# Writing the shifted image inside the feed-forward phase instead of in a phase of its own

### Which function is being tuned?

```python
for i, shift in enumerate((0, SHIFT)):          # SHIFT = 7 // 2
    t = _swin_block(t, p, shift, rpi, amask)

def _swin_block(x, p, shift, rpi, amask):
    h = _layernorm(x, p['n1g'], p['n1b']).reshape(B, H, W, C)
    if shift > 0:
        h = jnp.roll(h, (-shift, -shift), axis=(1, 2))
    ...                                         # window attention -> o
    if shift > 0:
        h = jnp.roll(h, (shift, shift), axis=(1, 2))
    x = shortcut + h.reshape(B, H * W, C)
    y = _layernorm(x, p['n2g'], p['n2b'])
    y = jax.nn.gelu(y @ p['w1'].T + p['b1'], approximate=False)
    return x + y @ p['w2'].T + p['b2']
```

### What was edited?

The roll phase goes. In the first feed-forward phase VectorE, behind each strip's addition, waits for that addition and makes its three copies of the strip into XN; the text columns are copied at the head of the phase. GpSimd, which had no work in this phase, makes its three copies of a strip once the addition of the next strip is done (for the last strip of a pair, once its own is done, since its rows come from the pair's first strip). The copies are the same, written out 32 times instead of in a loop. XN's old strip has been read by TensorE before the addition of that strip is released. The second feed-forward phase stays as it was.

```diff
                 mlp_phase(nc, keep, l)
                 if l == 0:
-                    roll_phase(nc, keep)
                     keep["X"], keep["XN"] = keep["XA"], keep["XB"]
...
+    S = WIN // 2
+
+    def rolled(copy, u, carry):
+
+        s = u % STRIPS
+        views = lambda t, n: t[:, unit_at(n):unit_at(n) + UTOK].rearrange("p (w r c) -> p w r c", w=STRIPS, r=WIN)
+        src, dst = views(X, u - s + (s + carry) % STRIPS), views(XN, u)
+        rd, rs = (slice(0, WIN - S), slice(S, WIN)) if carry == 0 else (slice(WIN - S, WIN), slice(0, S))
+        copy(dst[:, :, rd, 0:WIN - S], src[:, :, rs, S:WIN])
+        copy(dst[:, 0:STRIPS - 1, rd, WIN - S:WIN], src[:, 1:STRIPS, rs, 0:S])
+        copy(dst[:, STRIPS - 1, rd, WIN - S:WIN], src[:, 0, rs, 0:S])
...
         @block.vector
         def _(dve):
+            if l == 0:
+                for pair in range(PAIRS):
+                    at = pair * TOK + SIDE * SIDE
+                    nc.vector.tensor_copy(XN[:, at:at + TXT], X[:, at:at + TXT])
             for u in range(UNITS):
                 dve.wait_ge(pe_y, u + 1)
                 at = X[:, unit_at(u):unit_at(u) + UTOK]
                 nc.vector.scalar_tensor_tensor(at, ps_y[u % 2][:, 0:UTOK], w(f"b2{l}"), at, ALU.add, ALU.add).then_inc(dve_y, 1)
-def roll_phase(nc, keep):
...
+                if l == 0:
+                    dve.wait_ge(dve_y, u + 1)
+                    rolled(nc.vector.tensor_copy, u, 0)
+
+        if l == 0:
+            @block.gpsimd
+            def _(pool):
+                for u in range(UNITS):
+                    pool.wait_ge(dve_y, u + 2 if u % STRIPS < STRIPS - 1 else u + 1)
+                    rolled(nc.gpsimd.tensor_copy, u, 1)
```

### What does the profiler show before the change?

One profiled execution on the slowest core, in us unless ns is written; L12 is line 12 of the kernel. 1 busy time (PEld: TensorE's weight loads), 2 busy tenths in 40 slices (PEclk: granted clock), 3 DMA queues, 4 the chain that ended last, 5 costly groups with the idle time before them and its releaser, 6 DMA issues.

```text
span 3900.4 us, 95853 instructions
## 1 busy us (share of the span) xinstructions
PE 3699.5 (95%) x30726; PEld 2421.7 (62%) x30726; DVE 2585.5 (66%) x5501; ACT 2222.9 (57%) x4879; POOL 823.4 (21%) x1358
## 2 busy tenths in 40 slices
PE   8799999895999998989999999999999999999998
PEld 3366666533666664347777777777677777767765
DVE  2399999726999995256666666666566666666563
ACT  3366666563666665645555555555555555555554
POOL 0155555404555552210000000000000000000000
PEclk9799999997999999989999999999999999999999
DMA  1000000000000000000000000000000000000000
GB/s 55 1 1 0 0 0 0 0 1 1 0 0 0 0 0 1 1 1 3 3 4 3 3 3 4 3 3 3 5 3 3 3 3 4 3 3 3 4 3 4
DMA packets 28213, 13.21 MB, mean 3 GB/s; under 512 B 27728, under 2 KB 27792, under 8 KB 27920
## 3 DMA queue, kind: packets, MB, share of 16 engines
q1 hardware_dynamic: 28112, 11.92, 1.2%
HBM read 5.42 MB, written 6.49 MB: 3 GB/s over the span
## 4 chain that ended last, share of the span: by engine, by line
PE 55%; DVE 1%; issue 0%; ACT 0%; DVEq 0%; ACTq 0%
PE gl_ps L1338 15%; PE gl_ps L1328 10%; PE gl_ps L1313 8%; PE gl_ps L1329 7%; PE gl_ps L1394 2%; PE gl_ps L1389 1%; PE gl_ps L1387 1%; PE gl_ps L1388 1%; PE gl_ps L1362 1%; PE gl_ps L1402 1%; PE gl_ps L1372 1%; PE gl_ps L1367 1%; PE gl_ps L1360 1%; PE gl_ps L1319 1%; PE gl_ps L1378 1%; PE gl_ps L1397 1%
## 5 line engine op out<-in xcount | busy, mean ns | idle before, releaser
L1562 DVE TENSOR_REDUCE gl_mp<-gl_ps 128x1 f32<-128x396 f32 x1728 | 945.1, 566 | 702.0 <-PE gl_ps L1313 695.3
L1467 ACT ACTIVATE gl_p<-gl_ps 128x352 f32<-128x352 f32 (+1 forms) x1800 | 823.0, 462 | 573.9 <-PE gl_ps L1329 531.5
L1328 PE MATMUL gl_ps<-gl_qh,yhl 128*128 128x352 f32 (+1 forms) x1800 | 708.6, 394 | 4.7 <-issue 3.0
L1338 PE MATMUL gl_ps<-gl_p,yn 128*64 128x352 f32 x3456 | 606.6, 472 | 0.0
L1329 PE MATMUL gl_ps<-gl_ql,yhl 128*128 128x352 f32 (+1 forms) x1800 | 582.7, 324 | 0.0
L1313 PE MATMUL gl_ps<-yhl,gl_qpre 128*128 128x396 f32 x1728 | 566.1, 349 | 3.0 <-DVE gl_mp L1562 2.3
L954 POOL TENSOR_TENSOR att_t<-att_t,att_m 128x392 f32<-128x392 f32 x512 | 429.5, 844 | 258.9 <-DVE att_m L863 258.8
L1328 PEld LDWEIGHTS gl_ps<-gl_qh,yhl 128*128 128x128 f32 (+1 forms) x1800 | 340.1, 189 | 228.2 <-issue 197.1
L1689 POOL COPY gl_xc<-XA 128x352 f32 (+1 forms) x72 | 34.7, 483 | 1741.7 <-PE gl_ps L1362 1741.7
L763 ACT ACTIVATE att_e<-att_t 128x392 f32<-128x392 f32 x512 | 271.0, 530 | 191.9 <-POOL att_t L954 191.9
L867 DVE RECIPROCAL att_rden<-att_ps_o 128x196 f32<-128x196 f32 x256 | 351.5, 1373 | 10.5 <-PE att_ps_o L652 10.5
(11 more groups left out here) (263 smaller groups left out, 5515.4 us busy)
## 6 DMA issues: line engine op xcount, KB each, us to landing
out<-gl_res SPq DMA_DIRECT2D x72, 64.0 KB, 1.7
WE<-packed SPq DMA_DIRECT2D x1, 2731.5 KB, 9.1
out<-gl_res SPq DMA_DIRECT2D x72, 24.0 KB, 1.4
XA<-patches SPq DMA_DIRECT2D x1, 1176.0 KB, 18.2
WG<-packed SPq DMA_DIRECT2D x1, 930.5 KB, 11.9
XA<-patches SPq DMA_DIRECT2D x1, 392.0 KB, 13.2
txt_tok<-text SPq DMA_DIRECT2D x1, 64.0 KB, 3.2
```

Source lines behind the costliest of these rows:

```text
L1328: mm(o, y[:, 128 * k:128 * k + r], qh[:, :], start=True, stop=False)
L1338: mm(ps_o[64 * (k % 2):64 * (k % 2) + 64, 0:QC], v, p[k % RING][0:r, :], start=k < 2, stop=k >= KT - 3).then_inc(pe_pv, 1)
L1467: a_(p[k % RING][0:r, :], ps_s[k % 2][0:r, 0:QC], ACT.Exp).then_inc(act_p, 1)
L1562: v.tensor_reduce(mp[:, k:k + 1], ps_m[k % 2][:, 0:NC], AXX, ALU.max).then_inc(dve_mx, 1)
```

### How long did it take before?

| | |
|---|---|
| median of 3 runs | 3905.26 us (3902.57 to 3906.31) |
| the profiled execution | 3902.26 us, span 3900.4 us |
| TensorE busy | 3699.5 us (95%) |
| VectorE busy | 2585.5 us (66%) |
| ScalarE busy | 2222.9 us (57%) |
| GpSimd busy | 823.4 us (21%) |
| granted TensorE clock, mean | 0.978 of full speed |

### What happened to the run time?

The edit saved 1.1% of the run time.

The changed kernel takes 3863.17 us (median of 4 runs, 3856.19 to 3865.75) against 3905.78 us before (4 runs, 3902.57 to 3906.8): a ratio of 0.989 with a 95% interval of 0.9878 to 0.9902, or 42.6 us less. The profiled execution after took 3860.81 us, its span is 41.4 us shorter than that of before.

What follows compares the result with a forecast made beforehand. The prediction took TensorE to set the feed-forward pace and its 41.34 us idle during the shifting copies to lie on the path. Sum: 3905.3 - 39.3 - 2.5 = 3863.5 us, range 3859 to 3867.

Steps and rivals of the forecast that it cites:

- 39.3 us less up to the first attention matmul: Between first feed-forward phase and next attention: first matmul near 871.5 instead of 910.83 us, 31 of 32 strips hidden behind matmuls.
- The copies fit: In the feed-forward phase: a strip's copies cost 0.54 us on VectorE, 0.60 on GpSimd, with a strip passing every 2.9 us.
- one strip for GpSimd: After the last feed-forward addition: only the last strip's GpSimd copies stay on the path, 0.6 us.
- The semaphore: After the last addition ends at 870.17 us: about 0.1 us before GpSimd's copies.
- the closing of the block: From the last copy to the first attention matmul: same as before, 0.5 to 0.7 us.
- 2.5 us for the clock: Attention's opening: without the idle time its slow matmul pairs could take half, some 3 us less; counted as 2.5.
- the possibility: Attention's opening: it keeps TensorE waiting, so the clock may fall again; 2.5 us counted instead of some 3.
- The way to a slower kernel: Feed-forward phase: copies delay each of 32 strips, 36.5 us, attention waits some 5 us more; near 3908 us, slower 0.01.

### Why was the prediction right?

The main cause is the overlap. Before, all 32 strips were copied in a phase in which TensorE waited, and the attention could not begin until it was over: 41.29 us passed from the start of the last feed-forward addition to the first attention matmul. In the changed kernel it is 2.38 us. With the copies overlapped but left in loops it was 3.21 us, and that kernel took 3865.43 us against 3901.47 before it; with the phase kept and only written out it was 20.65 us, and 3882.9 us against 3902.78. So the overlap removes the phase whatever the copies look like, and writing them out halves it only where it stays.

- The forecast said 39.3 us less up to the first attention matmul. Measured: 41.29 - 2.38 = 38.91 us. The copies fit, as it argued from VectorE's 3.80 busy us in 20: VectorE rose to 8.38, TensorE stayed at 20.00, and the 32 additions span 90.9 us against 90.8.
- The missing 0.4 us is in the end, where it counted one strip for GpSimd, 0.6 us. Measured: GpSimd copies two strips after the last addition, from 870.79 to 871.96 us, 1.17 us, because the last strip but one takes rows of the last and waits for the same addition. So 30 of 32 strips vanish from GpSimd's path, not 31. The semaphore (0.06 us, 0.1 forecast) and the closing of the block (0.52, 0.5 to 0.7 forecast) were as it said. Without any strip copies the 2.38 us became 1.13, so all the copies together cost 1.25 us.
- It counted 2.5 us for the clock. The one profiled execution gave 2.53 us: the attention's opening, from its first matmul to VectorE's first addition of the window bias, took 9.85 us instead of 12.38. Its granted clock was 1.00 (2.4 GHz) throughout, where before it was 0.50 (1.2 GHz) for about the first 8 us, and the time went where ScalarE waits for matmuls. That the clock is the cause is shown by the old phase with matmuls added on TensorE until 2.3 us before the attention opens: the first matmul pair took 0.93 us instead of 1.67, as in the changed kernel. That run also shows that the size was partly luck: the clock fell after the first pair and the opening took 11.90 us, after nearly the same pause. From 0.5 to 2.5 us were seen once the clock was up when the opening began; the forecast named the possibility and still counted near the top of it.
- The way to a slower kernel that it named, 36.5 us of copies getting in the way of the feed-forward phase, did not come about at all: the additions span 90.9 us with the copies between them, and 90.8 us with the strips' copies left out.
- What it did not see: in the old phase only half of the time was copying. Fixed addresses alone made the kernel 19.9 us faster. This changed no number of the forecast, since the loops fit under the matmuls too: with the copies overlapped but in loops the additions span 91.3 us.
- That 3863.5 us met the measured median of 3863.17 to 0.3 us is closer than the runs themselves agree, which lie between 3856.19 and 3865.75 us. The terms are confirmed by the trace; the last microsecond is luck.

### What carries over to other kernels?

A phase in which the busiest engine only waits can be hidden in the phase that produces its data, if the engines that would do the work have room in each step and each piece can start as soon as its inputs are done; what stays is the pieces that need the last result, and a piece that also needs its neighbour's result makes that two. Where such a phase must stay, look at how much of it is the work: a loop of short operations with computed addresses spent 0.73 of 1.24 us per round on something else. An idle gap taken away can give back TensorE's clock behind it, but count that only in part: here it was worth 0.5, 1.2 and 2.5 us in three kernels whose clock was up when the next phase opened.

### What did the runs show of the hardware?

- The length of a pause did not tell here how soon the clock falls. After 2.43 us of idle TensorE it stayed at 1.00 through the 9.85 us of the opening in the changed kernel, after 2.34 us it fell to 0.50 about 2 us into the opening where matmuls had filled the old phase, and after 1.19 us it fell in the middle of the opening where the strips' copies were left out. The Trainium skill, "TensorE: Matmul & The Clock Gate", Part 1, states that the monitor's window runs freely and does not start with the kernel, so that the moment of a change differs from run to run. These three traces, one each of three kernels, agree with that; none of them shows the window itself.
- The same code ahead of the change differed by 5.2 us between two executions: the first feed-forward addition came at 774.0 us with the strips' copies left out and at 779.2 in the changed kernel. Of this, 1.0 us was there at the first attention's first matmul (159.98 against 160.96 us; the granted clock between 100 and 150 us was 1.00 in the first and 0.81 in the second), and 1.6 us came in that attention's opening (12.9 us against 14.5; the clock from 170 to 175 us was 0.94 and 0.50). The remaining 2.6 us was not followed up.
- GpSimd's copy of 96 columns took 0.33 to 0.35 us beside VectorE's copies and 0.27 us in the last strip, when VectorE was done; VectorE's copy of 84 columns took 0.20 us before GpSimd had begun and 0.28 to 0.30 us beside it. The Trainium skill, "GPSIMD Engine Reference", 1. Specifications, states that GpSimd's memory interfaces are shared with VectorE, with contention where VectorE's instruction runs in a two-port mode or has two inputs on chip memory (SBUF). The trace agrees that copies on both slow one another a little; it does not show in which mode VectorE's copies, which have one input, ran.
